# Linear attention with a mixture of experts: fourth up projection ahead of the query sums, head marks in dead columns of x, first expert block weighted amid the products, two copies on ScalarE

### What does this kernel compute?

```python
# x: (4, 1024, 128); 16 heads of 64; 8 experts of 192 hidden columns, the best 2 of each token
xn = layernorm(x)
q, k, v = heads(xn @ wq.T), heads(xn @ wk.T), heads(xn @ wv.T)
phi_q = exp(q @ omega.T - 0.5*sum(q*q)) / 8          # phi_k likewise
kv_cumsum = cumsum(phi_k[..., :, None] * v[..., None, :], axis=tokens)
k_cumsum  = cumsum(phi_k, axis=tokens)
out = einsum(phi_q, kv_cumsum) / (einsum(phi_q, k_cumsum) + 1e-6)
attention = merge_heads(out) @ wo.T + bo
# mixture: h = xn @ W1[e], g = xn @ W3[e]; y = (silu(h) * g) @ W2[e], weighted by the gates
return x + attention + mixture
```

### What does the change do?

Seven things move. (1) `up(3)` stands ahead of `sum_queries`, and later blocks' projections (`up(5)`, `up(6)`) and `spread`, `scores`, `down` are put in a new order; block 6 uses the two OUT banks. (2) The marks of the heads, of which there were two copies (`of_head`, `head_rows`), are written once, into the columns of `x_high` and `x_low` that hold the prefix's tokens, when no projection reads those any more; both `project_q` and `spread` read them there. (3) GpSimd weights block 0 before the product of pair 5. (4) The sums over pairs go 0 to 4, 6, 7, 5. (5) The copy of the denominators goes from VectorE to ScalarE. (6) So does the high part of the reciprocals. (7) ScalarE and VectorE take their work in an order to match.

```diff
@@ buffers
-        of_head = sb("of_head", [P, INNER], F32R, before_queries)
-        head_rows = sb("head_rows", [P, INNER], F32R)
...
-            return {0: (H, bank_of(("g", 0))), 1: (SCORES.start, SCORES.start + 1), 2: OUT, 4: OUT}.get(n, (H, G))
+            return {0: (H, bank_of(("g", 0))), 1: (SCORES.start, SCORES.start + 1), 2: OUT, 4: OUT, 6: OUT}.get(n, (H, G))
...
+        SUMMED_IN_ORDER = [*PAIRS_OF_POOL[:-1], *range(len(PAIRS_OF_POOL), PAIRS), PAIRS_OF_POOL[-1]]
...
+        def head_rows(pairs):
+            part = (x_high, x_low)[pairs.start // PAIRS_IN_HALF]
+            assert pairs.stop <= (pairs.start // PAIRS_IN_HALF + 1) * PAIRS_IN_HALF
+            first_col = pairs.start % PAIRS_IN_HALF * P
+            return part[:, first_col:first_col + len(pairs) * P]
@@ GpSimd
-                constant(nc.gpsimd.tensor_copy(of_head[:, :].rearrange("p (h d) -> p h d", d=HEAD),
-                                               marks[:, :].unsqueeze(2).broadcast_to([P, HEADS, HEAD])))
...
+            pool.wait_ge(arg_psum, HALVES * FIRST_OWN)
+            for half in range(HALVES):
+                heads = slice(half * HEADS_IN_HALF, (half + 1) * HEADS_IN_HALF)
+                nc.gpsimd.tensor_copy(head_rows(range(half * PAIRS_IN_HALF, (half + 1) * PAIRS_IN_HALF)).rearrange("p (h d) -> p h d", d=HEAD),
+                                      marks[:, heads].unsqueeze(2).broadcast_to([P, HEADS_IN_HALF, HEAD])).then_inc(heads_marked, 1)
             pool.wait_ge(gate_done, 1)
...
-            pool.wait_ge(q_raw_psum, HALVES * OWN)
-            nc.gpsimd.tensor_copy(head_rows[:, :].rearrange("p (h d) -> p h d", d=HEAD),
-                                  marks[:, :].unsqueeze(2).broadcast_to([P, HEADS, HEAD])).then_inc(heads_marked, 1)
...
+            for pair in PAIRS_OF_POOL[:-1]:
+                times_query(pair)
+            weigh(0)
+            times_query(PAIRS_OF_POOL[-1])
+            for n in range(1, BLOCKS):
+                weigh(n)
@@ ScalarE
+            def copy_den():
+                act.wait_ge(den_psum, 1)
+                nc.scalar.activation(den[:, :], psum[:, DEN, 0:P], ACT.Copy).then_inc(den_copied, 1)
+
+            def rec_upper():
+                act.wait_ge(rec_inverted, 1)
+                nc.scalar.activation(per_head_parts[:, :, 0:HEADS], per_head[:, :, :], ACT.Copy).then_inc(rec_high_ready, 1)
...
             gate_unit(2)
+            gate_unit(3)
             hid_upper(0)
-            gate_unit(3)
+            copy_den()
             hid_upper(1)
+            rec_upper()
             gate_unit(4)
             hid_upper(2)
-            act.wait_ge(rec_turned, 1)
-            nc.scalar.activation(per_head_t[0:2 * HEADS, :], psum[0:2 * HEADS, REC_TURNED, :], ACT.Copy).then_inc(rec_ready, 1)
+            gate_unit(5)
+            copy_rec()
             hid_upper(3)
-            gate_unit(5)
@@ VectorE
-            def copy_den():
-                dve.wait_ge(den_psum, 1)
-                nc.vector.tensor_copy(den[:, :], psum[:, DEN, 0:P]).then_inc(den_copied, 1)
...
-                then(nc.vector.reciprocal(per_head[:, :, :], den_by_token[:, :, :]))
-                then(nc.vector.tensor_copy(high_part, per_head[:, :, :]))
+                nc.vector.reciprocal(per_head[:, :, :], den_by_token[:, :, :]).then_inc(rec_inverted, 1)
+
+            def rec_lower():
+                high_part, low_part = per_head_parts[:, :, 0:HEADS], per_head_parts[:, :, HEADS:2 * HEADS]
+                dve.wait_ge(rec_high_ready, 1)
                 nc.vector.tensor_tensor(low_part, per_head[:, :, :], high_part.bitcast(F32), ALU.subtract).then_inc(rec_split, 1)
...
-            copy_den()
             hid_lower(0)
             invert()
             hidden(3)
+            rec_lower()
             hid_lower(1)
             hidden(4)
             hid_lower(2)
+            hidden(5)
             scale_query(0)
             hid_lower(3)
-            hidden(5)
+            scale_query(1)
             mask(0)
-            scale_query(1)
             hidden(6)
@@ TensorE
-                for pair in range(PAIRS):
+                for pair in SUMMED_IN_ORDER:
...
-                    pe.wait_ge(hid_ready, 5)
+                    pe.wait_ge(hid_ready, 7)
...
-                    pe.wait_ge(hid_ready, 1)
+                    pe.wait_ge(silu_ready, 1)
                     pe.wait_ge(summed_to[1], PAIRS)
...
-                    pe.wait_ge(hid_ready, {4: 3, 5: 4}.get(n, n))
+                    pe.wait_ge(hid_ready, {4: 3, 5: 4, 6: 5, 7: 6}.get(n, n))
...
             up(2)
+            up(3)
             sum_queries()
-            up(3)
+            down(0)
             turn_den()
-            down(0)
             up(4)
+            up(5)
+            turn_rec()
             down(1)
-            turn_rec()
+            spread(0)
+            up(6)
+            spread(1)
+            scores(0)
             down(2)
-            spread(0)
-            up(5)
             down(3)
-            scores(0)
-            spread(1)
-            up(6)
```

More of the change, by code:

```diff
@@ L77, in linear_attention_plus_moe @@
         k_t = sb("k_t", [P, PAIRS, SPAN])
-        before_queries = ExitStack()
-        sb("before_of_head", [P, PAIRS * SPAN - INNER], while_in=before_queries)
-        of_head = sb("of_head", [P, INNER], F32R, before_queries)
-        before_queries.close()
         q_t = sb("q_t", [P, PAIRS, SPAN])
@@ L253, in linear_attention_plus_moe @@
         den_turned = sem("den_turned")
+        rec_inverted = sem("rec_inverted")
+        rec_high_ready = sem("rec_high_ready")
         rec_split = sem("rec_split")
@@ L413, in linear_attention_plus_moe @@
         RANK_CONSTS = IDENT_CONSTS + EXPERTS
-        Q_CONSTS = RANK_CONSTS + 2 + 2 + 1
+        Q_CONSTS = RANK_CONSTS + 2 + 2
         DEN_CONSTS = Q_CONSTS + 3
@@ L571, in _, with times_query @@
             split(ffn_in[2], w2_raw, w2_low, w2_high, ffn_low_ready, BLOCKS, PIECE)
-            pool.wait_ge(q_raw_psum, HALVES * OWN)
-            nc.gpsimd.tensor_copy(head_rows[:, :].rearrange("p (h d) -> p h d", d=HEAD),
-                                  marks[:, :].unsqueeze(2).broadcast_to([P, HEADS, HEAD])).then_inc(heads_marked, 1)
-            for pair in PAIRS_OF_POOL:
+            def times_query(pair):
                 pool.wait_ge(summed_to[1], pair + 1)
@@ L581, in _, with weigh @@
                                         ALU.mult).then_inc(q_sums_ready["pool"], 1)
-            for n in range(BLOCKS):
+            def weigh(n):
                 pool.wait_ge(expert_w_in[n], 16 * len(experts_of(n)))
@@ L765, in hid_upper, with copy_rec @@
                 nc.scalar.activation(hid_high[:, n % 2, :], hid_w[:, n % 2, :], ACT.Copy).then_inc(hid_high_ready, 1)
+            def copy_den():
[4 more added lines that the diff above has]
+                nc.scalar.activation(per_head_parts[:, :, 0:HEADS], per_head[:, :, :], ACT.Copy).then_inc(rec_high_ready, 1)
+            def copy_rec():
+                act.wait_ge(rec_turned, 1)
+                nc.scalar.activation(per_head_t[0:2 * HEADS, :], psum[0:2 * HEADS, REC_TURNED, :], ACT.Copy).then_inc(rec_ready, 1)
             gate_unit(0)
@@ L1019, in mask @@
                                         ALU.mult).then_inc(masked_ready, 1)
-            def copy_den():
-                dve.wait_ge(den_psum, 1)
-                nc.vector.tensor_copy(den[:, :], psum[:, DEN, 0:P]).then_inc(den_copied, 1)
             def invert():
-                high_part, low_part = per_head_parts[:, :, 0:HEADS], per_head_parts[:, :, HEADS:2 * HEADS]
                 dve.wait_ge(den_turned, 1)
@@ L1204, in project_q @@
                 if pair == 0:
+                    pe.wait_ge(heads_marked, HALVES)
                     pe.wait_ge(q_norm_copied, 1)
-                mm(bank, of_head[:, at], per_head_t[:, :], start=False, stop=True).then_inc(q_arg_psum, 1)
+                mm(bank, head_rows(range(pair, pair + 1)), per_head_t[:, :], start=False, stop=True).then_inc(q_arg_psum, 1)
             def values(i):
@@ L1367, in sum_queries @@
                         last = mm(psum[t * GROUP:(t + 1) * GROUP, DEN, 0:P], to_head[:, first_col:first_col + GROUP],
-                                  k_sums[:, pair, t * P:(t + 1) * P], start=(pair == 0), stop=(pair == PAIRS - 1),
+                                  k_sums[:, pair, t * P:(t + 1) * P], start=(pair == SUMMED_IN_ORDER[0]), stop=(pair == SUMMED_IN_ORDER[-1]),
                                   skip_group_check=True)
@@ L1387, in spread @@
                 if pair == 0:
-                    pe.wait_ge(heads_marked, 1)
                     pe.wait_ge(rec_ready, 1)
@@ L1391, in spread @@
                     pe.wait_ge(q_scaled, pair)
-                mm(psum[:, REC, :], head_rows[:, pair * P:(pair + 1) * P], per_head_t[:, :], start=True,
+                mm(psum[:, REC, :], head_rows(range(pair, pair + 1)), per_head_t[:, :], start=True,
                    stop=True).then_inc(rec_psum, 1)
```

### What did one profiled run look like?

How to read it: one execution, slowest core, us unless ns; L and a number is a source line. 1 busy time by engine, 2 the same in 40 slices (tenths; PEclk the granted TensorE clock), 3 DMA queues, 4 the chain that set the end, 5 groups by cost and what they waited for, 6 DMA issues and landing times.

```text
span 149.3 us, 2787 instructions; the slowest of 8 cores (147.3 to 149.3 us)
## 1 busy us (share of the span) xinstructions
PE 137.2 (92%) x1047; PEld 105.8 (71%) x1047; DVE 102.5 (69%) x187; ACT 68.1 (46%) x123; POOL 66.4 (44%) x83
## 2 busy tenths in 40 slices
PE   6798899999999899999999586999999999999992
PEld 6676675567679787877886363678877877877671
DVE  1556979987574589699999279469484655746433
ACT  3144773886491768567639144323431322322120
POOL 6100386999100029999999984333403031130000
PEclk9999999999999999999999999999999999999999
DMA  4798991000000000022365934000000000000002
GB/s 101 180 250 254 313 330 62 2 0 0 2 0 4 0 0 2 9 18 45 107 183 111 149 98 116 23 4 0 0 4 0 0 0 4 0 0 4 0 0 70
DMA packets 9500, 9.13 MB, mean 61 GB/s; under 512 B 1136, under 2 KB 7952, under 8 KB 9488
## 3 DMA queue, kind: packets, MB, share of 16 engines
q1 hardware_dynamic: 9488, 8.97, 22.8%
HBM read 8.69 MB, written 0.28 MB: 60 GB/s over the span
## 4 chain that ended last, share of the span: by engine, by line
PE 37%; POOL 6%; DVE 5%; ACT 4%; issue 3%; DVEq 0%; POOLq 0%
PE psum L1356 6%; PE psum L1416 6%; PE psum L1126 6%; PE psum L1409 5%; PE psum L1128 5%; PE psum L1127 5%; POOL k_sums L580 5%; PE psum L1392 2%; DVE hid_low L1061 1%; PE psum L1206 1%; POOL hid_w L590 1%; ACT phi L652 1%; PE psum L1202 1%; PE psum L1203 1%; PE psum L1201 1%
## 5 line engine op out<-in xcount | busy, mean ns | idle before, releaser
L590 POOL TENSOR_TENSOR hid_w<-hid,expert_w 128x512 f32<-128x512 f32 x12 | 15.6, 1307 | 33.0 <-DVE hid L1054 20.3
L1016 DVE TENSOR_TENSOR masked<-psum,causal 128x1024 f32<-128x1024 f32 x8 | 9.8, 1225 | 8.6 <-PE psum L1356 8.5
L1054 DVE TENSOR_TENSOR hid<-psum,silu 128x512 f32<-128x512 f32 x12 | 8.2, 690 | 8.7 <-ACT silu L684 4.9
L765 ACT ACTIVATE hid_high<-hid_w 128x512 fp32r<-128x512 f32 x12 | 7.4, 626 | 13.7 <-POOL hid_w L590 13.5
L684 ACT ACTIVATE silu<-psum 128x512 f32<-128x512 f32 x12 | 7.1, 598 | 14.2 <-PE psum L1128 13.8
L491 POOL CAST w_high<-w_raw 128x512 fp32r<-128x512 f32 x9 | 5.5, 613 | 17.2 <-issue 17.2
L493 POOL TENSOR_TENSOR w_low<-w_raw,w_high 128x512 fp32r<-128x512 f32 x9 | 11.7, 1295 | 0.7
L652 ACT ACTIVATE phi<-arg 128x512 f32<-128x512 f32 x16 | 9.9, 627 | 4.2 <-DVE arg L864 4.2
L864 DVE SCALAR_TENSOR_TENSOR arg<-half_norm,psum 128x512 f32<-128x512 f32 x16 | 11.0, 686 | 1.1
L854 DVE TENSOR_REDUCE half_norm<-sq 128x8 f32<-128x512 f32 x16 | 10.8, 677 | 0.4 <-ACT sq L642 0.4
L551 POOL TENSOR_TENSOR phi_sum<-phi_sum,phi 128x512 f32<-128x512 f32 x8 | 10.2, 1291 | 1.7 <-ACT phi L652 1.6
(11 more groups left out here) (183 smaller groups left out, 348.6 us busy)
## 6 DMA issues: line engine op xcount, KB each, us to landing
w_raw<-w SPq DMA_DIRECT2D x3, 768.0 KB, 11.8
expert_w<-gate_rows SPq DMA_DIRECT2D x8, 256.0 KB, 10.0
expert_w<-gate_rows SPq DMA_DIRECT2D x8, 128.0 KB, 10.1
wk_rows<-wk SPq DMA_DIRECT2D x2, 256.0 KB, 4.3
wq_rows<-wq SPq DMA_DIRECT2D x1, 512.0 KB, 7.1
wq_raw<-wq_t SPq DMA_DIRECT2D x2, 256.0 KB, 7.7
wv_full<-wv_t SPq DMA_DIRECT2D x2, 256.0 KB, 8.6
wo_raw<-wo_t SPq DMA_DIRECT2D x1, 448.0 KB, 13.0
```

What stands on the lines that cost most here:

```text
L590: nc.gpsimd.tensor_tensor(hid_w[:, n % 2, :], hid[:, n % 2, :], expert_w[:, n, :], ALU.mult).then_inc(weighted, 1)
```

### How fast was the old version?

| What | Value |
|---|---|
| median of 3 runs | 152.13 us (151.5 to 152.46) |
| the profiled execution's own time | 151.05 us |
| its span on the slowest core (core 2) | 149.3 us |
| spans of the 8 cores | 147.3 to 149.3 us |
| TensorE (PE) busy | 137.2 us, 92% |
| VectorE (DVE) busy | 102.5 us, 69% |
| ScalarE (ACT) busy | 68.1 us, 46% |
| GpSimd (POOL) busy | 66.4 us, 44% |
| granted TensorE clock, core 2 | 1.000 |

### What happened to the run time?

Run time went down by 3.3%.

The changed kernel takes 147.08 us (median of 4 runs, 146.88 to 148.01) against 152.3 us of the kernel before beside it (151.5 to 152.93): a ratio of 0.9672, 95% interval 0.9609 to 0.9735, which is 5.0 us less (4.0 to 6.0). The profiled execution took 146.88 us and spans 145.1 us on its slowest core, core 7; the other cores span 143.1 to 144.8 us.

What follows compares the result with a forecast made beforehand. TensorE was taken as the limit up to 75 us and from 100 us; between, 2.9 of some 4 us of its unused time would go: 152.1 - 2.9 = 149.2 us, range 148.1 to 151.0.

Steps and rivals of the forecast that it cites:

- the sign: Whole kernel: the change makes it faster, chance 0.82; within one per cent 0.14, slower 0.04.
- the stage: Between 75 and 100 us, in the query sums and denominators: the change acts there, 2.9 of some 4 us go.
- the tail: From 100 us on, where TensorE is the limit: claimed unchanged.
- the early cast: Up to 75 us, GpSimd's first cast of the marks: not followed; TensorE was taken as the limit there.
- the products start a microsecond earlier: GpSimd's products from 76.91 us: begin about 1 us earlier as the 1.04 us cast moves into idle time.
- Weighting block 0 before the sixth product: GpSimd's products: costs about 1.3 us, sixth ends near 85.6 against 85.3 us, but block 0's halves are ready when sums end.
- the gaps that go: TensorE before the steady part: of some 4 us unused, 2.9 go; about 1.3 left, as 0.6, 0.5 and 0.2.
- The way to the other side: Later weighting or slowed VectorE returns 4 us of gaps, held projections add 1.8 us of waits: 153.9 us; slower, chance 0.04.

### Why the prediction had the sign right and the size too small

The prediction was 149.2 us with a range of 148.1 to 151.0; the kernel took 147.08 us, 5.0 us less than before (4.0 to 6.0) where 2.9 us less had been forecast. The way and the stage were right. Two steps of the sum failed: the gain between the first up projection and the second pair's scores was sized too small (2.9 us; measured 3.8), because more gaps were left in the forecast than came, and the first 75 us were put at no gain (measured 0.77).

**The main cause.** Most of TensorE's idle time between the first up projection and the second pair's scores went away: its waits there fell from 3.9 us (seven of them) to 0.6 us (two), and the stretch from 24.20 to 20.38 us. Another 0.77 us came from the first half of the kernel (58.97 to 58.20 us). Everything from the second scores to the end kept its length (49.31 and 49.30 us). Four parts of the change were put back one at a time in the changed kernel, and the stretch read at full clock: the fourth up projection behind the query sums costs 1.15 us, block 0 weighted behind all products 1.2 us, GpSimd's cast of the marks ahead of the products 0.93 us, the two copies on VectorE 0.5 us. These add to 3.8 us, as much as the whole difference of that stretch, though that is not quite a partition: with the last three undone together the stretch was 22.8 us, 2.45 us longer and not 2.65, and the 1.4 us that are then left to the new order are more than the 1.15 us of the fourth projection. With GpSimd's early cast of the marks put back the first half is 0.85 us longer.

**Right in the main: the stage, and that the tail stays.** The forecast said that TensorE is the limit up to about 75 us and from 100 us on, and that the change acts between. The stage of the sums and denominators did give most of it, and the tail neither gave nor took. Up to 75 us the statement was wrong by 0.77 us (see the early cast below).

**Right: the products start a microsecond earlier.** GpSimd's products of sums and queries were to begin earlier because its cast of the marks ahead of them goes. They began 1.1 us after the first up projection before and with it now; with that cast put back they began 1.0 us after it, and the second scores came 0.93 us later. Weighting block 0 before the sixth product was to make that one end 0.3 us later; counted from the first up projection it ended at 9.68 us instead of 9.48.

**Mis-sized: the gaps that go.** The forecast took 4 us of gaps and said that 2.9 go, 1.3 being left. Its own figures do not agree: 4 less 1.3 is 2.7, and its start of the second pair's scores at 96.9 instead of 100.0 us would be 3.1. The 4 us was right (3.9 of waits). It left 0.6 before the last sums, 0.5 before the sixth projection and 0.2 before the first spread. The trace has 0.40 us before the last sums, 0.2 before the first down projection and next to nothing (0.06 us or less) before the other two. The 0.5 us came from a walk through VectorE's in-order list that ran late: the product of block 3 ended at 88.22 us, and the projection that waits for it began at 88.27 us, just behind the one before it. The forecast also counted idle time alone. On core 2 before and core 7 after, waits gone are 3.3 us, and TensorE's busy time in the stretch fell too, by 0.7 us (20.37 to 19.69) for the same 150 matmuls. A cause that fits is that behind a wait the first 128x512 matmul takes 0.31 to 0.34 us until the next one starts (85.78 to 86.09 us after the change), against 0.23 in dense work, and that the matmul ahead of a wait runs its 0.39 us out; there are fewer waits now. No run set this apart.

**Missed, a term put at nothing: the early cast.** The forecast followed only the second of GpSimd's two casts of the marks. The first one, 1.04 us at 19.3 us, stood ahead of three additions of features on GpSimd, and I took GpSimd to be off the path there. VectorE's two normalisations of x (128x128, 0.34 us when nothing is in their way) each ran into one of those additions, and took 2.39 us for the two. With the cast gone the additions end 1.1 us earlier (6.8 instead of 7.9 us after GpSimd's first refinement of the roots), only the first normalisation is caught, and the two take 1.55 us, so VectorE goes on 0.85 us earlier, and TensorE's next transposition of normalised x, which had waited 0.38 us for VectorE, comes 0.84 us earlier. With that cast alone put back they took 2.38 us again, and the first half of the kernel was 59.0 to 59.1 us instead of 58.2. This fits what the Trainium skill says, page "SBUF — State Buffer", section "SBUF: two separate sides": VectorE and GpSimd share a port pair as an exclusive lock, which whichever starts first holds for its whole instruction; on VectorE's side that is said of an operation in a mode with two ports or with two inputs in SBUF. The trace agrees so far as the caught operation ends with the addition each time, 0.08 us behind it (23.54 and 23.46, 24.77 and 24.69 us before; 24.12 and 24.04 after). No run here shows which mode the normalisation, which has one large input, ran in.

**The way to the other side did not come.** It had the gaps handed back by later weighting or by VectorE slowed beside GpSimd. VectorE's lower halves were slowed (1.46 us instead of 0.68 beside a weighting), but TensorE waited only 0.6 us in the whole stage. How near it is, the runs show: with the new order kept, both casts back, block 0 weighted behind all products and the two copies on VectorE, no gain cleared the noise (ratio to the kernel before 1.0001, 0.9941 to 1.0061). TensorE then waits once for 2.6 us, and behind that wait five of eight cores were granted half the clock, 1.2 GHz, for some microseconds; on the slowest core the granted clock was 0.50 to 0.52 from 88 to 94 us. The forecast's other side had waits in it, but not this price of one.

**What stays open.** The two stretches give 4.6 us at full clock. The rest of the measured 5.0 is within its interval; a share may be that some cores before had a short dip of the clock (one of eight in the profiled execution, with 60.09 instead of 58.97 us for its first half) and none in the profiled execution after, but reruns of the changed kernel had such dips too (4 of 32 core records, against 15 of 88 of the kernel before); that is not shown. Why some cores keep their clock through the same wait of 2.0 us and others do not wasn't found. The new places of the fifth and sixth up projections and the new order of the sums over the pairs were never run alone.

### What carries over to other kernels?

Sum the waits of the limiting engine over the stage that a reordering touches and ask of each whether it is still there afterwards, since here nearly all went (3.9 to 0.6 us of waits, 3.8 us of stretch). When work is taken off an engine that is not the limit, look at what stands behind it there: if its next operations overlap VectorE's, moving them shifts who is caught (0.8 us from a cast of 1.04 us at a place where GpSimd was not taken for the limit). A reordering that gathers short waits into one long one can lose its gain to the clock: the order alone shortened the stretch by 1.4 us at full clock, and no gain in time cleared the noise.

### What did the runs show of the hardware?

- After a wait of 2.0 to 2.1 us TensorE's clock fell to 1.2 GHz on five of eight cores (granted 0.61 and 0.53 in the two windows behind it), and on three it stayed at 2.4 GHz after a wait of the same length. After a wait of 2.6 us it fell on five of eight as well. In the same stage waits of at most 0.8 us in the kernel before, of 1.39 us with the cast of the marks back ahead of the products and of 1.24 us with the fourth projection behind the sums left it at 2.4 GHz on all eight cores. What it cost: 22.8 to 22.9 us instead of 21.6 for the stretch, and after the longer wait 23.6 to 24.9 instead of 22.8.
- The clock also fell where TensorE had not waited: on core 4 of the kernel before it was 0.57 in the window from 46 to 50 us, with TensorE busy all the time from 42 us on. Just before, it ran 15 matmuls with one column each in 1.81 us (from 44.35 us). The other seven cores ran the same and kept 2.4 GHz.
- A 128x128 normalisation on VectorE took 0.34 us alone and 1.2 to 1.3 us, to the end of GpSimd's addition, when it met a 128x512 addition of GpSimd (1.3 us each). VectorE's lower halves of the experts' blocks took 1.08 and 1.46 us instead of 0.68 when they met a product or a weighting of GpSimd, and ended 0.54 us behind it. A reduction over 128x512 kept its 0.68 us beside the additions (21.79 to 22.46 us before).
- The strided cast of the reciprocals' high part (128x64) took 0.75, 0.41 and 0.19 us on VectorE in three kernels, and 0.26 us on ScalarE.
